# A new static order for the steps of a transformer stack on five engines

### Which function is being tuned?

```python
def attn_layer(x, Wqkv, qs, ksc, Wo):
    b, n, _ = x.shape
    qkv = x @ Wqkv
    q, k, v = jnp.split(qkv, 3, -1)
    sh = lambda t: t.reshape(b, n, HEADS, DIM_HEAD).transpose(0, 2, 1, 3)
    q, k, v = (sh(q), sh(k), sh(v))
    q = l2norm(q) * qs
    k = l2norm(k) * ksc
    ...
    q = q * cos * scale + rotate_half(q) * sin * scale
    inv = 1.0 / scale
    k = k * cos * inv + rotate_half(k) * sin * inv
    out = local_attention(q, k, v)
    out = out.transpose(0, 2, 1, 3).reshape(b, n, INNER)
    return out @ Wo

def ffn_layer(x, g, bln, W1, b1, W2, b2):
    mu = x.mean(-1, keepdims=True)
    var = ((x - mu) ** 2).mean(-1, keepdims=True)
    xn = (x - mu) / jnp.sqrt(var + 1e-05) * g + bln
    hg = xn @ W1 + b1
    a, gate = jnp.split(hg, 2, -1)
    return a * jax.nn.gelu(gate, approximate=False) @ W2 + b2
```

### What was edited?

`PERIOD` and the table `AT` get other numbers; nothing else is edited. Every engine has the same steps, each with the waits of its own, in another order where the sorted times cross. With the order of the projections and v pieces the banks that they use follow.

```diff
--- before.py
+++ after.py
@@ -702,44 +702,44 @@
 
 
 
-        PERIOD = 36.57
+        PERIOD = 35.917
         AT = {
-            "proj": (0.0, 1.41, 7.47, 9.55, 12.71, 16.65, 22.61, 25.44),
-            "square": (1.56, 3.1, 8.67, 10.68, 14.54, 17.74, 23.7, 26.53),
-            "copy": (1.09, 5.28, 9.71, 12.36, 16.58, 18.24, 24.2, 28.3),
-            "ss": (2.82, 4.15, 12.08, 13.45, 16.24, 19.7, 24.34, 28.31),
-            "root": (3.6, 7.36, 12.86, 15.93, 20.39, 25.5, 28.57, 31.64),
-            "cos": (2.2, 6.84, 14.16, 16.95, 17.68, 21.08, 25.05, 32.64),
-            "sin": (1.75, 5.94, 10.37, 14.51, 18.97, 22.04, 27.15, 30.22),
-            "add": (3.53, 9.01, 14.89, 17.72, 20.46, 23.57, 31.0, 33.41),
-            "scale": (6.22, 12.79, 15.62, 19.04, 22.26, 27.65, 32.02, 36.28),
-            "flip": (6.99, 13.64, 17.58, 21.62, 23.54, 28.58, 32.78, 37.45),
-            "keep": (7.63, 15.04, 18.71, 22.26, 24.67, 31.38, 34.04, 38.58),
-            "v": (26.72, 33.26, 35.59, 41.16),
-            "vkeep": (30.48, 36.97, 40.12, 42.27),
-            "scores": (24.02, 29.93, 39.74, 42.09),
-            "shift": (26.29, 33.66, 41.38, 43.98),
-            "exp": (27.76, 35.13, 42.85, 45.69),
-            "sum": (29.02, 37.1, 45.34, 47.03),
-            "pT": (32.22, 38.86, 47.05, 48.74),
-            "pTkeep": (32.86, 40.62, 47.7, 49.38),
-            "pv": (44.92, 47.54, 50.68, 52.02),
-            "okeep": (46.7, 50.56, 52.6, 53.57),
-            "move": (37.67, 42.97),
-            "out": (54.58,),
-            "xadd": (58.33,),
-            "xflip": (58.86,),
-            "stats": (59.4,),
-            "rstd": (61.34,),
-            "xn": (62.19,),
-            "xnflip": (62.97,),
-            "xnT": (63.55,),
-            "up": (64.23, 65.58, 67.87),
-            "gelu": (65.3, 67.5, 68.94),
-            "hh": (67.12, 68.14, 69.78),
-            "down": (70.71,),
-            "xdone": (72.58,),
-            "tables": (-1.6,)}
+            "proj": (0, 0.86, 2.16, 6.858, 12.15, 15.718, 21.687, 26.167),
+            "square": (1.526, 2.016, 5.826, 8.556, 14.126, 17.196, 22.743, 30.066),
+            "copy": (1.056, 3.636, 5.356, 8.086, 16.726, 17.686, 23.233, 29.596),
+            "ss": (2.183, 3.38, 12.132, 13.329, 15.84, 17.853, 23.4, 33.171),
+            "root": (3.104, 6.094, 12.888, 14.498, 18.774, 23.912, 26.902, 33.927),
+            "cos": (2.775, 4.577, 12.724, 15.235, 19.035, 20.364, 27.332, 31.786),
+            "sin": (1.724, 4.714, 8.944, 10.324, 17.394, 20.384, 25.522, 30.264),
+            "add": (3.972, 7.704, 13.921, 16.108, 19.759, 21.904, 28.527, 32.555),
+            "scale": (5.182, 11.542, 14.645, 18.445, 21.299, 27.937, 29.251, 36.148),
+            "flip": (7.718, 13.01, 16.578, 20.718, 22.547, 28.747, 31.767, 37.637),
+            "keep": (9.516, 14.616, 18.156, 21.354, 23.703, 30.556, 33.406, 38.423),
+            "v": (27.027, 30.047, 32.647, 35.057),
+            "vkeep": (32.446, 32.926, 35.786, 36.266),
+            "scores": (23.087, 24.467, 39.635, 41.295),
+            "shift": (24.672, 26.002, 41.689, 43.019),
+            "exp": (26.116, 27.446, 43.533, 44.963),
+            "sum": (30.231, 33.763, 44.349, 45.904),
+            "pT": (32.207, 38.937, 46.235, 47.627),
+            "pTkeep": (34.536, 40.023, 47.053, 48.303),
+            "move": (33.569, 36.909),
+            "pv": (44.175, 45.155, 49.575, 50.555),
+            "okeep": (46.563, 49.553, 51.663, 52.153),
+            "out": (53.035,),
+            "xadd": (56.886,),
+            "xflip": (57.384,),
+            "stats": (57.87,),
+            "rstd": (59.149,),
+            "xn": (59.949,),
+            "xnflip": (61.864,),
+            "xnT": (62.503,),
+            "up": (63.804, 65.104, 66.824),
+            "gelu": (65.133, 67.603, 67.983),
+            "hh": (65.758, 68.308, 68.698),
+            "down": (69.524,),
+            "xdone": (71.235,),
+            "tables": (-0.269,)}
         AT["weights"] = (max(AT["move"]) + 0.1,)
         ORDER = [(at + PERIOD * i, i, step, n) for i in range(TURNS) for step, row in AT.items() for n, at in enumerate(row)]
```

### What did one profiled run look like?

The page is one execution under the profiler, slowest core; times in us unless marked ns, Lnnn a source line. Parts: engine busy times, 40 slices in busy tenths (PEclk is TensorE's granted clock), DMA queues, the critical chain, the costliest instruction groups (busy, mean ns, idle before and its releaser), DMA issues. The chain is left out here.

```text
span 783.8 us, 17076 instructions; the slowest of 8 cores (774.5 to 783.8 us)
## 1 busy us (share of the span) xinstructions
PE 645.2 (82%) x6120; PEld 413.3 (53%) x6120; DVE 606.6 (77%) x1302; ACT 488.4 (62%) x1045; POOL 442.4 (56%) x516
## 2 busy tenths in 40 slices
PE   9206589999899999999999999985367878796994
PEld 6106246566656666665656565653233435563563
DVE  4997588989698989898989998876678665653445
ACT  2020577979687979797978879782255746562220
POOL 4001889797779797979788797941264141500000
PEclk9658799999999999999999999999667989898798
DMA  6800000001510241042106000010050000000000
GB/s 150 215 4 0 0 25 26 25 25 49 140 33 17 50 139 48 2 125 63 49 2 187 25 26 25 26 48 2 11 170 1 1 1 1 1 2 2 1 0 13
DMA packets 34244, 33.91 MB, mean 43 GB/s; under 512 B 6513, under 2 KB 26610, under 8 KB 34162
## 3 DMA queue, kind: packets, MB, share of 16 engines
q1 hardware_dynamic: 33440, 32.49, 14.9%
q10 hardware_dynamic: 722, 0.35, 0.3%
HBM read 21.55 MB, written 0.26 MB: 28 GB/s over the span
## 5 line engine op out<-in xcount | busy, mean ns | idle before, releaser
L825 POOL TENSOR_TENSOR stack_t<-stack_qc,stack_sinq 128x256 f32<-128x256 f32 x192 | 147.0, 787 | 49.5 <-ACT stack_qc L863 49.5
L819 POOL TENSOR_TENSOR stack_rn<-stack_ss,all_neg_half 128x8 f32<-128x8 f32 x96 | 162.2, 1689 | 12.9 <-DVE stack_ss L1060 12.9
L932 PE MATMUL stack_q_ps<-early_wqk,stack_XT 128*128 128x512 f32 x192 | 105.8, 637 | 1.7 <-DVE stack_qk L1079 1.7
L878 ACT COPY early_QT<-stack_tr_ps 64x256 f32<-64x256 f32 x192 | 70.6, 368 | 47.7 <-PE stack_tr_ps L944 42.5
L1060 DVE TENSOR_REDUCE stack_ss<-stack_sq 128x8 f32<-128x512 f32 x96 | 65.0, 677 | 9.1 <-ACT stack_sq L859 9.1
L944 PEld LDWEIGHTS stack_tr_ps<-all_first_ident,stack_qk 128*128 128x128 f32 x384 | 44.7, 142 | 48.1 <-DVE stack_qk L1079 29.3
L859 ACT ACTIVATE stack_sq<-stack_q_ps 128x512 f32<-128x512 f32 x96 | 58.3, 607 | 18.4 <-PE stack_q_ps L932 18.3
L944 PE MATMUL stack_tr_ps<-all_first_ident,stack_qk 128*128 128x128 f32 x384 | 60.8, 282 | 9.1 <-DVE stack_qk L1079 8.7
L830 POOL TENSOR_TENSOR stack_t<-stack_t 128x512 f32<-128x512 f32 x48 | 61.1, 1272 | 2.5 <-DVE stack_t L1068 0.7
L863 ACT COPY stack_qc<-stack_q_ps 128x512 f32<-128x512 f32 x96 | 57.1, 595 | 3.0 <-PE stack_q_ps L932 1.4
L957 PEld LDWEIGHTS stack_s_ps<-early_KT,early_QT 128*64 128x64 f32 x1536 | 48.7, 138 | 17.6 <-issue 17.6
(11 more groups left out here) (329 smaller groups left out, 1546.5 us busy)
## 6 DMA issues: line engine op xcount, KB each, us to landing
stack_V<-stack_V SPq DMA_DIRECT2D x24, 384.0 KB, 3.4
early_wqk<-in_wqkv SPq DMA_DIRECT2D x12, 512.0 KB, 6.0
early_wv<-in_wqkv SPq DMA_DIRECT2D x6, 512.0 KB, 7.6
early_wo<-in_wo SPq DMA_DIRECT2D x6, 512.0 KB, 9.6
early_w<-in_w SPq DMA_DIRECT2D x6, 341.0 KB, 8.2
stack_V<-stack_V SPq DMA_DIRECT2D x24, 64.0 KB, 3.2
early_w<-in_w SPq DMA_DIRECT2D x6, 192.0 KB, 6.7
late_moe_w_g<-in_moe_w_g SPq DMA_DIRECT2D x1, 1024.0 KB, 9.2
```

What stands on the lines that cost most here:

```text
L819: pool.tensor_tensor(rn[:, n, :], ss[:, n, :], neg_half[:, 0:8], ALU.pow).then_inc(rn_made.sem, 1)
L825: last = pool.tensor_tensor(o, x, s, ALU.mult)
L878: copy(QT[rows, 2 * g:2 * g + 2, 4 * t:4 * t + 4, h, :], tr_ps[rows, 0:2, :].rearrange("p c (w x) -> p c w x", x=W))
L932: mm(bank(i, step, n)[:], hT(n % 2), wqk[:, p, n // 2].rearrange("p c n -> p (c n)"), start=True, stop=True) \
```

### How long did it take before?

| what | before |
|---|---|
| timed executions | 782.71, 784.0, 786.71 us |
| span of the profiled execution, slowest core (core 2) | 783.8 us |
| spans of all cores in it | 774.5 to 783.8 us |
| TensorE busy, whole span | 645.2 us (82%) |
| VectorE busy | 606.6 us (77%) |
| ScalarE busy | 488.4 us (62%) |
| GpSimd busy | 442.4 us (56%) |
| mean granted TensorE clock, die 0 and die 1 | 0.920, 0.914 |

### What was predicted before the run?

TensorE was taken to bound the steady turns of the stack, at 35.66 us per turn. Savings of 6.8 us over eleven periods and about 0.7 at the end, 7.5 off 784.0, gave 776.8 us, range 773.0 to 783.5.

### What happened to the run time?

Change in run time: +0.35%.

The changed kernel took 786.12 us (median of 18 executions, 784.01 to 838.38), the kernel before 784.22 in the executions beside it. The ratio is 1.0035, with a 95% interval of 1.0021 to 1.005: slower by 0.35%.

A forecast was written before the change was run, and what follows sets the result against it.

The forecast's parts named there:

- With the same error the turn becomes 36.0 to 36.1 us: Steady turns of the six-layer stack: new period 35.917 us plus the old plan's 0.1 to 0.2 us difference from the chip.
- the term of 6.8 us: Six-layer stack: 0.62 us off each of eleven periods, 6.8 us saved in all.
- TensorE's busy time, 35.66 us per turn, is a floor that both plans stay above: Steady turns: TensorE is the limit, busy 71.31 of 73.00 us over two turns; the new turn stays above 35.66 us.
- About 0.7 at the end of the last turn: End of the stack's last turn: about 0.7 us saved, beside the gain from the eleven periods.
- one late copy on ScalarE or one late power on GpSimd stalls it once in every turn: Steady turns: with 0.26 us slack, TensorE stalls 1 us each, kernel 793 us; slower by over 0.5% got 0.06.
- the three rotating banks hold nothing up: New order of projections and v products: the three rotating banks were followed through it, no use found ahead of its release.

### Why was the prediction wrong?

The prediction was 776.8 us against 784.0, because the table's new period is 0.65 us shorter and the old plan had been met within 0.2 us. (Its terms, 6.8 and 0.7 us, give 776.5.) The measured outcome is 0.35% slower, and it has one cause for the missing gain and another for the loss: a collision of VectorE and GpSimd, made by the new order, used up 0.38 us of the gain in each turn, and the new order at the end of the last turn made the stack and what follows it almost 4 us longer.

- **"With the same error the turn becomes 36.0 to 36.1 us": this step failed.** The turn took 36.66 us against 36.63 before, so the term of 6.8 us measured nothing. The error of the plan is no constant that carries over: it is made anew by each order. In the new order the scaling of chunk 3 starts while GpSimd's sine product still reads SBUF; it takes 1.07 instead of 0.68 us, GpSimd's next power 2.1 instead of 1.64. With VectorE's order changed at this one place the turn fell to 36.28 us. This is the main cause of the missing gain: half of the 0.75 us between plan and chip. The Trainium skill, page "SBUF — State Buffer", section "Who interferes with whom", names this pair of operands as one that contends, and the trace agrees. The kernel before had the same kind of collision in its trace, a scaling of 1.14 us beside a pair of sine products that took 1.86 instead of 1.41 to 1.43, and its turn was still within 0.1 us of its plan; so it was there to be read that such a pair costs time, and so was where the new table puts the two, but not that this one would lie on the path.
- **That TensorE's steps last as long as the plan says was taken for granted.** The other half, 0.36 us, is TensorE's own: two v products, one behind the first and one behind the last products of the feed-forward part, take 0.96 us to the next start where the table has 0.86, and the products and flips between them add the rest. That is read from the traces and was not isolated by a run.
- **That TensorE's busy time, 35.66 us per turn, is a floor that both plans stay above** didn't decide anything: the busy time itself moved with the order, from 35.8 to 35.3 us per turn, while the turn stayed as it was. TensorE waits more, 0.79 us at one place where VectorE's softmax work now lies in one row; that wait stands in the new plan, and it stayed when the turn fell to 36.28.
- **"About 0.7 at the end of the last turn" had the wrong sign.** The end of the stack takes 1.0 us longer and what follows it 2.7 us. This is the main cause of the loss. With all turns as before and only the last turn's end in the new order, on TensorE and VectorE, the kernel took 1.004 times the time before (1.0 to 1.0081), a median core 782.0 instead of 778.1 us. Inside the stack both orders count. With TensorE's, the output projection goes ahead of the next stage's flips and the last sum into x comes later; with only TensorE's order put back, the end of the stack lost the whole excess (54.65 against 56.0 us). With VectorE's, the next stage's square root, ahead of the gelu on ScalarE, waits 2.06 to 2.31 us, and the last product runs at half clock, 2.84 instead of 1.53 us; with only VectorE's order put back the wait was gone on all eight cores and the half clock on seven, but the sum came later, and nothing was won (55.85 us). Behind the stack, the untouched stages take 223.8 instead of 221.1 us, with 77.1 instead of 66.9 us at half clock.
- **The rival, "one late copy on ScalarE or one late power on GpSimd stalls it once in every turn", was near to what happened**: a power is late in every turn, but with it a scaling on VectorE, and what they cost together is 0.38 us and not 1; it used up the gain rather than turning it over. The rival had no collision in it. The prediction gave 6 in 100 to a slowdown of over 0.5% and 19 in 100 to a change within 0.5%, and the latter came.
- **That the three rotating banks hold nothing up was nearly right.** In the steady turns of the changed kernel no product waits for a bank. The weights of the second v product of each turn do: their load waits 0.27 us for the scaling that frees the bank, while TensorE still works on what stands ahead, and 0.25 in the kernel without the collision, where this product is 0.07 us late.

What stays open: why the clock falls where it does behind the stack. That the order moves it is shown by the kernel with only its end changed, in one profiled execution; within one kernel the cores still part (five of the eight had 66 to 67 us of half clock before, three had 78 to 85, and took 3 to 4.5 us longer behind the stack). A longer stretch without a break isn't by itself the price: half clock lasts 27.3 to 37.5 us at a time on all cores of the changed kernel and 20.5 on six of eight before, but in the kernel with the new turns and the old end it lasts 20.5 on all eight, and three of them took 225 us behind the stack. That kernel gave ratio 1.0006 (0.9971 to 1.004), so how much of the 2.7 us an old end gives back in every execution isn't settled either, nor is how TensorE's and VectorE's orders share it.

### What carries over to other kernels?

A static order made from durations measured one by one is good for what those durations leave out: check the new order for pairs of instructions that slow each other (here VectorE with two SBUF inputs against a GpSimd read) and for products whose spacing depends on their predecessor, before believing its period. Look at the ends apart from the steady part: a table for the steady turn also orders the first and the last, where steps of the next stage meet it, and there 1 to 2 us in the stack became almost 4 with what follows it. When an order changed on two engines at once, put back each by itself before naming the one at fault: here what looked like TensorE's doing, the 2.06 us wait, was VectorE's. If nearly every instruction keeps its planned place and one pair of rows has odd durations, that pair is where to begin.

### What did the runs show of the hardware?

- A collision costs both sides: 0.39 us on a VectorE instruction of 0.68, 0.47 us on the GpSimd power (128x8) that follows, although the power reads only 8 elements of each input in a partition. What counts is which starts first. Started 0.9 us into such a power, in the kernel with the order swapped, the same scaling took 0.68 us and the power 1.66. In the kernel before, a power that began 0.17 us behind the start of such a scaling took 2.03 us, and the scaling 0.68.
- The time at half clock behind the stack depends on the order of the last 20 us: with eleven turns alike, 66.9 us (kernel before) against 74.8 (only the end changed), and 2.0 us more in stages that are instruction for instruction the same. These are medians over the cores of one profiled execution each.
- Seventeen microseconds more at half clock went with 4.5 us more there: 66.2 us of it with 220.8 us behind the stack, 83.4 with 225.3, both in the kernel before. Other pairs of cores give other rates: 78.0 us went with 224.1.
- Besides full and half clock the traces have a granted clock of 0.81, on two cores for 106 and 111 us behind the last sum, where the stages behind the stack took 231.4 and 230.1 us.
